# First layer's attention: the rows of maxima at row 32, directly behind the 32 rows in use

**Profiler page.** The page is one execution under the profiler, slowest core; times in us unless marked ns, Lnnn a source line. Parts: engine busy times, 40 slices in busy tenths (PEclk is TensorE's granted clock), DMA queues, the critical chain, the costliest instruction groups (busy, mean ns, idle before and its releaser), DMA issues. The chain is left out here.

```text
span 2948.6 us, 62784 instructions
## 1 busy us (share of the span) xinstructions
PE 2609.3 (88%) x15822; PEld 1819.0 (62%) x15822; DVE 1905.1 (65%) x4691; ACT 1415.5 (48%) x2269; POOL 1236.8 (42%) x1750
## 2 busy tenths in 40 slices
PE   4649999999999968999957289999999998899998
PEld 2425555545455547999956156666666665799998
DVE  3678888888888822322237578888888885233344
ACT  1306666666666642222235046666666665344433
POOL 1031121211212124553011268888888886355423
PEclk9969999999999988999965589999999999999999
DMA  6843434444444446665269188888888884777765
GB/s 232 272 96 66 74 66 77 70 73 72 68 76 67 75 181 195 212 209 177 69 172 300 32 190 198 192 195 191 196 190 197 190 197 119 205 228 231 218 181 156
DMA packets 502080, 457.24 MB, mean 155 GB/s; under 512 B 119824, under 2 KB 361328, under 8 KB 499696
## 3 DMA queue, kind: packets, MB, share of 16 engines
q1 hardware_dynamic: 449232, 367.05, 52.0%
q0 software_dynamic: 20000, 55.68, 5.2%
q10 hardware_dynamic: 32768, 33.57, 4.5%
HBM read 216.94 MB, written 111.21 MB: 111 GB/s over the span
## 5 line engine op out<-in xcount | busy, mean ns | idle before, releaser
L1565 DVE TENSOR_REDUCE d_maxima<-d_ps_m 128x1 f32<-128x512 f32 x1024 | 676.0, 687 | 104.4 <-PE d_ps_m L1638 94.5
L1530 ACT ACTIVATE d_probs<-d_ps_s 128x1024 f32<-128x1024 f32 x512 | 503.7, 1022 | 369.3 <-PE d_ps_s L1619 369.3
L2191 ACT ACTIVATE d_probs<-d_ps_s 128x512 f32<-128x512 f32 (+1 forms) x704 | 365.2, 563 | 237.3 <-PE d_ps_s L2390 236.4
L1638 PE MATMUL d_ps_m<-d_k,d_q 96*128 96x512 f32 x1024 | 397.7, 432 | 19.6 <-DVE d_ps_o L1546 19.1
L1498 POOL DMA_INDIRECT slots_in<-d_rows,d_index x128 | 124.0, 969 | 691.0 <-DMA d_rows<-xn 632.0
L1070 PEld LDWEIGHTS c_ps_y<-c_down,c_hT 128*128 128x128 f32 x3328 | 403.4, 193 | 9.2
L1070 PE MATMUL c_ps_y<-c_down,c_hT 128*128 128x128 f32 x3328 | 406.3, 275 | 0.0
L1058 PE MATMUL c_ps_h<-c_xT,c_up 128*128 128x256 f32 x1664 | 402.6, 386 | 0.0
L1106 POOL DMA_INDIRECT routed<-c_y,c_tags x288 | 277.2, 962 | 291.8 <-DVE c_y L1241 216.3
L2281 DVE CUSTOM_DVE_ANT_0 d_masked<-d_ps_m,mask 128x384 f32<-128x384 f32 (+1 forms) x512 | 298.3, 621 | 113.7 <-PE d_ps_m L2415 111.4
L1638 PEld LDWEIGHTS d_ps_m<-d_k,d_q 96*128 96x128 f32 x1024 | 196.0, 192 | 275.7 <-DVE d_maxima L1565 220.9
(11 more groups left out here) (292 smaller groups left out, 3476.5 us busy)
## 6 DMA issues: line engine op xcount, KB each, us to landing
d_qk<-d_parts SPq DMA_DIRECT2D x768, 128.0 KB
c_down<-in_down SPq DMA_DIRECT2D x152, 256.0 KB, 2.9
d_x<-d_x_parts ACTq DMA_DIRECT2D x192, 128.0 KB
c_up<-in_up SPq DMA_DIRECT2D x76, 258.0 KB, 3.1
c_up<-in_up SPq DMA_DIRECT2D x76, 256.0 KB, 2.7
c_rows<-slots_in SPq DMA_DIRECT2D x144, 132.0 KB, 2.6
d_q<-q SPq DMA_DIRECT2D x128, 128.0 KB
slots_in<-w_pads POOLq DMA_DIRECT2D x9, 1056.0 KB, 5.6
```

The costliest lines, as they stand in the source:

```text
L1530: act.activation(probs[:, offset % PROBS, 2 * pair:2 * pair + 2, 0:wide], pair_scores(kb, pair), ACT.Exp, scale=L.scale).then_inc(exps, 1)
L1565: dve.tensor_reduce(maxima[:, h, qb:qb + 1], ps_m[r][:, :], AX.X, ALU.max).then_inc(drained, 1)
L1638: mm = pe.matmul(bank[:, 0:wide], q[g][0:M_ROW, h, qb * P:(qb + 1) * P], k[g][0:M_ROW, h, 0:wide], start=True, stop=True)
L2191: act.activation(probs[kb][:, i * heads:(i + 1) * heads, :], ps_s[r][:, 0:heads * wide].rearrange("p (h n) -> p h n", h=heads), ACT.Exp, s ...
```

**Timings so far.**

| what | before |
|---|---|
| time, median of 3 | 2951.28 us (2946.4 to 2955.67) |
| profiled execution | 2950.31 us, span 2948.6 us |
| matmuls for maxima, 96 rows x 512 columns | 1024, mean 432 ns |
| matmuls for scores, 98 rows x 512 columns | 1024, mean 407 ns |
| probabilities times v, 128 rows, 9 columns of weights | 2048, mean 594 ns |
| GpSimd fills of 96 x 2048 | 8, 1794 ns each |
| granted TensorE clock, 320 to 1000 us | 1.00 |

**Reference program.**

```
x: 16 x 512 x 128; per layer:
xn = layernorm(x)
s  = attention(xn)            # 16 heads of 8
g  = silu(experts(xn))        # 8 routed experts, 2 per token, and a shared one
x  = x + s * g
# first layer's attention
q = (xn Wq + bq) Wp per head ; k = (xn Wk + bk) Wp per head ; v = xn Wv + bv
attn = softmax(q k^T / sqrt(8)) ; s = attn v
```

**Patch.** The rows of maxima and of -1 move from rows 96 and 97 to rows 32 and 33 of the first layer's tiles. The two matmuls contract over 34 and 32 rows. The eight fills with zeros go, and with them the loads' wait for the fills. The second layer's attention has functions of its own and keeps row 96.

```diff
+FIRST_M_ROW = 32
...
-                        dst = q[ng][M_ROW:M_ROW + 2, :, :].bitcast(F32)
+                        dst = q[ng][FIRST_M_ROW:FIRST_M_ROW + 2, :, :].bitcast(F32)
...
                 for g in range(3):
-                    if USED < M_ROW:
-
-                        sp.wait_ge(cleared, 2 * (1, 2, GROUPS)[g])
                     load(0, g)
...
-                if USED < M_ROW:
-                    for g in range(GROUPS):
-                        pool.memset(k[g][0:M_ROW, :, :].bitcast(F32), 0.0).then_inc(cleared, 1)
-                        pool.memset(q[g][0:M_ROW, :, :].bitcast(F32), 0.0).then_inc(cleared, 1)
...
                 for g in range(GROUPS):
-                    pool.memset(k[g][M_ROW:M_ROW + 2, :, :].bitcast(F32), -1.0).then_inc(minus_one, 1)
+                    pool.memset(k[g][FIRST_M_ROW:FIRST_M_ROW + 2, :, :].bitcast(F32), -1.0).then_inc(minus_one, 1)
...
-                        mm = pe.matmul(out_ps, k[g][0:M_ROW + 2, h, kb * P:(kb + 1) * P],
-                                       q[g][0:M_ROW + 2, h, first(kb):SEQ], start=True, stop=True)
+                        mm = pe.matmul(out_ps, k[g][0:FIRST_M_ROW + 2, h, kb * P:(kb + 1) * P],
+                                       q[g][0:FIRST_M_ROW + 2, h, first(kb):SEQ], start=True, stop=True)
...
-                    mm = pe.matmul(bank[:, 0:wide], q[g][0:M_ROW, h, qb * P:(qb + 1) * P],
-                                   k[g][0:M_ROW, h, 0:wide], start=True, stop=True)
+                    mm = pe.matmul(bank[:, 0:wide], q[g][0:FIRST_M_ROW, h, qb * P:(qb + 1) * P],
+                                   k[g][0:FIRST_M_ROW, h, 0:wide], start=True, stop=True)
```

More of the change, by code:

```diff
@@ L1329, in attend @@
         out_out = S("out_out")
-        cleared, filled, drained, m_hi, m_split = (
-            S("cleared"), S("filled"), S("drained"), S("m_hi"), S("m_split"))
+        filled, drained, m_hi, m_split = (
+            S("filled"), S("drained"), S("m_hi"), S("m_split"))
         s_mm, exps, pv, o_copied, o_inv = S("s_mm"), S("exps"), S("pv"), S("o_copied"), S("o_inv")
```

**After the run.** New time over old: 1.307, so slower.

The changed kernel takes 3858.54 us (median of 4 runs, 3842.58 to 3870.66) against 2951.73 us, a ratio of 1.307 (95% interval 1.3018 to 1.3123). Between the first and the last matmul for the maxima lie 844.0 us before (202.3 to 1046.3) and 1750.5 us after (202.7 to 1953.2): the attention alone is 906.5 us longer. That is nearly all of the 920.3 us between the two profiled executions (spans of 2948.6 and 3868.9 us).

A forecast was written before the change was run, and what follows sets the result against it. TensorE was taken to bound the first layer's attention: 1152 changes of tiling at 0.10 to 0.21 us add 115 to 242 us to 2951.73, perhaps 3 to 6 us return from the fills; forecast 3160 us, range 2944 to 3210.

The forecast's parts named there:

- The step that failed: First layer's attention, score and maxima matmuls: time follows the 512 columns, which stay, so fewer rows alone save nothing.
- The changes of tiling: First layer's attention on TensorE: 34 and 32 rows are two tilings, 1152 more changes, 115 to 242 us; slower 0.73.
- a weight load that is no longer hidden: TensorE, at a change of shape: 0.11 us for the weight load, beside about 0.10 us for the change.
- The fills: Eight zero fills under VectorE's routing chain, which TensorE's start at 202.34 awaits; without them perhaps 3 to 6 us return.
- one copy of 3.38 us beside a fill: Sign in VectorE's routing chain: a copy takes 3.38 us beside a fill; removing fills perhaps returns 3 to 6 us.
- The strongest other way: First layer's attention: row height costs no change, only the fills' 3 to 6 us show, 2946 us; within 0.3%: 0.21.
- the rivals: Outcomes for the whole kernel other than slower: faster, chance 0.06, or within 0.3%, chance 0.21.

**Why the prediction was wrong.**

The forecast was slower, 3160 us (2944 to 3210); measured were 3858.54 us, against 2951.73 before. The direction was right, the size was off by 699 us, and one step carries it.

**The main cause: TensorE's granted clock.** The step that failed said that a matmul's time follows its 512 columns, which stay, so that fewer rows alone save nothing. In that it gave each matmul the time that it has at the granted clock of 1.00 of the kernel before, without saying so or giving a reason. With 32 and 34 rows the clock in the attention is 0.50 to 0.54 in each stretch of 200 us, so nearly always at the 1.2 GHz level, while TensorE is busy 200.00 of 200 us; before, it was 1.00, the 2.4 GHz level, with 192.54 of 200 us busy. One of the attention's 256 steps takes 3.80 us in the rare microseconds at the full clock and 6.70 us at the half; before the change it took 3.03. Two kernels show that the rows do it. With the maxima at rows 33 and 34 (contractions over 33 and 35 rows, which share a tiling, so that a step has no more changes than before) the clock averages 0.55 and the kernel takes 3545.23 us. With contractions over 62 and 64 rows, which again share a tiling, with the same number of changes and the added rows nothing but zeros, the clock rises to 1.00 part of the way in, stays there, and the kernel takes 3102.2 us (one run). The changes of tiling do not hold the clock down: with contractions over 64 and 66 rows and six changes in a step, as after the change, the clock reaches 1.00 and the kernel takes 3166.44 us. So the zero rows that were removed had carried no data, but had kept the clock up.

The Trainium skill, "TensorE: Matmul & The Clock Gate", part 1, section "What's actually happening", says that a hardware block "sets K/N based on how busy the PE has been recently"; K/N is there the share of the 2.4 GHz pulses that reach the array. This case's measurement decides against reading that as the share of time with a matmul running: from 600 to 800 us 100% of that went with 0.51 at 32 and 34 rows, and 96% with 1.00 at 96 and 98.

**The changes of tiling: right, and their price was in the stated bounds.** The forecast was that matmuls over 34 and 32 rows use the array in two ways (two tilings) and that each of 1152 more changes between them costs 0.10 to 0.21 us, 115 to 242 us in all. At the full clock a change cost about 0.19 us. In the kernel with 64 and 66 rows 200 us at 1.00 hold 883 TensorE records against 1042 before; on the 844 us of the attention that is some 150 us. In that kernel the transposes share the tiling of the scores, so 1024 changes are added and not 1152; at 0.19 us they are 195 us, of which TensorE's idle time of before (7.46 of 200 us, so 31 us of 844) can take a part. The forecast put about half of its upper price down to a weight load that is no longer hidden; no run separates that from the change itself.

The Trainium skill, "TensorEngine Tiling (Array Packing)", Key Properties, says that changing the tiling mode drains the engine. The traces agree for changes of rows: at the half clock a lone matmul for the maxima holds the next shape back by 0.72 us between 32 and 34 rows, and by 0.43 us between 33 and 35, which share a tiling.

**The sum.** 906.5 us more in the attention are, by this estimate, some 150 us for changes of tiling at the full clock, and some 750 us for the clock, the rest. The two don't simply add: a change that costs 0.19 us at 2.4 GHz costs 0.29 at 1.2. Taken in the other order, at a clock that is mostly low, the attention is 336 us shorter with 33 and 35 rows than with 32 and 34 (1414.1 against 1750.5 us), and that kernel is still 570 us behind the 844.0 of before. Either way the clock is the larger part.

**The fills: right in place, a little small, and by another path.** The zero fills were said to lie beside VectorE's routing chain, with one copy of 3.38 us beside a fill as the sign, and their removal to return 3 to 6 us. From VectorE's first routing instruction to TensorE's first matmul of the attention it was 35.5 us before (166.83 to 202.34) and 32.7 us after (170.03 to 202.7): 2.8 us, just below. That copy is down to 0.19 us, but this returns nothing: VectorE then waits 3.61 us for TensorE, and the instruction behind the wait starts 16.5 us after the first one in both kernels. The 2.8 us come from the running sums behind it, which take 7.3 us before (184.70 to 192.03) and 4.5 after (187.88 to 192.39). Before, they lay beside GpSimd's fill with -1, which ran behind the zero fills, and one of their copies took 1.53 us; now that fill ends ahead of them, and the copy takes 0.18. With the maxima at row 66, where the fill with -1 is early as well, the sums take 4.5 us too.

Before, timeline of VectorE and GpSimd:

```profile
183.38 0.69 DVE L835 COPY b_total<-d_ps_m 128x512 f32<-128x512 f32 x1
183.41 7.13 POOL L1480 MEMSET d_k<- 2x2048 f32 x4
185.49 1.53 DVE L841 COPY b_sum<-b_sum 128x16 f32<-128x16 f32 x1
```

After:

```profile
172.63 7.02 POOL L1474 MEMSET d_k<- 2x2048 f32 x4
186.56 0.69 DVE L836 COPY b_total<-d_ps_m 128x512 f32<-128x512 f32 x1 [3.61 <-PE d_ps_m L793]
188.67 0.18 DVE L842 COPY b_sum<-b_sum 128x16 f32<-128x16 f32 x1
```

**The strongest other way,** that row height alone costs no change and the time is 2946 us, did not happen: 66 and 68 rows, which keep the tiling of before, cost TensorE nothing once the clock was up, but 32 and 34 rows are two tilings. The case that the clock falls had no place among the rivals, and it was worth some 750 us here against some 150 for the changes.

What stays open: why the clock, with 62 to 68 rows, rises only after a while (between 480 and 500 us with 62 and 64 rows, 360 and 380 us with 64 and 66, 280 and 300 us with 66 and 68) and then stays up, and why with 32 to 35 rows it rises now and then and falls again. No run separated that, nor is it known how many rows between 35 and 62 are enough.

**What to carry to other kernels.**

When a matmul's contraction is cut, ask first what the granted clock will be, not only how many columns stream: read it by stretch in the profile, and take a product that the change doesn't touch (here 594 to 1022 ns) as the witness. Zero rows in a contraction cost TensorE no time here (200 us at the full clock held 1044 records with 66 and 68 rows and 1042 with 96 and 98) and paid for themselves twice, by the clock and by keeping neighbouring matmuls in one tiling. Matmuls of two row heights that alternate on the engine that bounds the stage should be brought to one tiling, or the changes counted: here about 0.19 us each at the full clock.

**What the runs showed that was not expected.**

The clock followed rows whose data are all zeros: contractions over 33 and 35 rows gave 3545.23 us, and 29 rows of zeros more gave 3102.2 us.

What TensorE did before a change of the clock repeats itself. In the traces of the changed kernel and of its four variants the clock rises twelve times between the first and the last matmul for the maxima: five times with 32 and 34 rows, four times with 33 and 35, and once in each of the others. Each rise comes in or directly behind the four transposes over 128 rows and 128 columns of a unit, though with 32 and 34 rows most of the 64 units pass without one. The kernel before rose ahead of its first transposes, at 224 us. The rise with 62 and 64 rows:

```profile
483.52 0.79 PE L1637 MATMUL d_ps_m<-d_k,d_q 62*128 62x512 f32 x1
484.24 1.11 PE L1678 MATMUL d_ps_m<-ident,d_o 128*128 128x128 f32 x4
485.29 0.74 PE L1618 MATMUL d_ps_s<-d_q,d_k 64*128 64x512 f32 x2
```

The nine falls, all of them with 32 to 35 rows, come within the products with v, whose weights have 9 columns, or at most one matmul behind them. With 33 and 35 rows TensorE had waited 0.52 to 0.53 us for ScalarE just ahead of those products each time; the kernel before waited there for up to 0.5 us 60 times between 240 and 1040 us, and its clock never fell.

A VectorE copy can last as long as GpSimd's fills do. With the maxima at rows 66 and 67 the fills run later, and the 128 x 64 copy that takes 0.19 us in the changed kernel took 11.23 us: it began at 183.14 us and ended at 194.37, when the last fill did (192.50 and 1.82 us). In the three other kernels with zero fills put back it took 11.22 to 11.24 us and ended with the last fill too. Timeline of the kernel with rows 66 and 67:

```profile
183.14 11.23 DVE L826 COPY tags<-b_p 128x64 f32<-128x64 f32 x1
...
192.50 1.82 POOL L1479 MEMSET d_q<- 66x2048 f32 x1
194.40 0.20 DVE L827 COPY tags<-b_p 128x64 f32<-128x64 f32 x1
```

So from VectorE's first routing instruction to TensorE's first matmul of the attention it is 40.2 us there (170.62 to 210.8), against 35.5 us before and 32.7 us after: the price of the fills hangs on which of VectorE's instructions they lie beside.
